# Sparse selection of an encoder layer: outputs kept in PSUM, two buffers of kept weights, the count above by a further pass

### Which function is being tuned?

```python
Q = src @ Qp_w.T + Qp_b
K = src @ Kp_w.T + Kp_b
V = src @ Vp_w.T + Vp_b
QK = jnp.einsum('bqr,bkr->bqk', Q, K) / math.sqrt(R)
aw = jax.nn.softmax(QK, axis=-1)
kk = max(1, int(s * 0.2))
topv, topi = jax.lax.top_k(aw, kk)
sparse_attn = jnp.zeros_like(aw).at[bi, si, topi].set(topv)
sparse_attn = sparse_attn / (jnp.sum(sparse_attn, axis=-1, keepdims=True) + 1e-09)
sparse_output = jnp.einsum('bqk,bkd->bqd', sparse_attn, V)
sig = jax.nn.sigmoid(lam)
fused = sig * dense_output + (1.0 - sig) * sparse_output
x = _layernorm(src + fused, ln1_g, ln1_b)
```

### What does the change do?

The sparse outputs of the eight tiles stay in three PSUM tiles (three, three and two outputs), and V gets a column of ones, so that each output carries its row's sum. Kept weights, their transposes in PSUM and in SBUF have two buffers each, and TensorE multiplies tile t-1 with V after it has transposed tile t. The search gets a 31st pass, which counts what lies above the final threshold, in place of the count in the selection. The marks are bfloat16, the count and row sum are no longer taken in the selection's operations, and two operations become one. The dense part and the input are added before the selection, and the outputs are scaled and added after it, bank by bank.

```diff
@@ -31,7 +31,9 @@
 BY_SIGN = TPB - BY_MASK
 HIGH_BITS = [1 << (13 - k) for k in range(14)] + [1]
 LOW_BITS = [1 << (15 - k) for k in range(16)]
-PASSES = len(HIGH_BITS) + len(LOW_BITS)
+PASSES = len(HIGH_BITS) + len(LOW_BITS) + 1
+SUMMED = P + 1
+PER_BANK = 3
 
 
 DEPTH, HEADS, DH = 6, 16, 64
@@ -90,7 +92,7 @@
         V_ONES = [sb(f"V_ONES{i}", [P, TPB, 2, 32]) for i in range(2)]
         SPARSE_Q = sb("SPARSE_Q", [RANK, SEQ])
         SPARSE_K = sb("SPARSE_K", [RANK, SEQ])
-        SPARSE_V = sb("SPARSE_V", [P, TPB, P])
+        SPARSE_V = sb("SPARSE_V", [P, TPB, SUMMED])
         WEIGHTS = sb("WEIGHTS", [P, TPB, SEQ])
         WEIGHT_SUM = sb("WEIGHT_SUM", [P, TPB])
         NEG_SCORE_MAX = sb("NEG_SCORE_MAX", [P, TPB])
@@ -108,18 +110,20 @@
         SIGN_BASE = sb("SIGN_BASE", [P, BY_SIGN])
         SIGN_BIAS = sb("SIGN_BIAS", [P, BY_SIGN])
         MISSING = sb("MISSING", [P, TPB])
-        KEPT_SUM = sb("KEPT_SUM", [P, TPB])
         DENOM = sb("DENOM", [P, TPB])
         DENOM_INV = sb("DENOM_INV", [P, TPB])
         MAX_HALF = sb("MAX_HALF", [P, 2, TPB, 2])
         NEG_MAX = sb("NEG_MAX", [P, 2, TPB])
         NEG_MAX_ROWS = sb("NEG_MAX_ROWS", [P, TPB, P], BF16)
         PROBS_T = sb("PROBS_T", [P, 8, SEQ])
-        TIED, TIE_RANK, ABOVE, KEPT = (PROBS_T[:, i, :] for i in range(4))
-        KEPT_T = PROBS_T[:, 4, :].rearrange("p (t d) -> p t d", t=TPB)
+        KEPT = [PROBS_T[:, i, :] for i in range(2)]
+        KEPT_T = [PROBS_T[:, 2 + i, :].rearrange("p (t d) -> p t d", t=TPB) for i in range(2)]
+        TIE_RANK = PROBS_T[:, 4, :]
         PROBS_T_BF = PROBS_T[:, :, :].rearrange("p i s -> p (i s)").bitcast(BF16).rearrange("p (i s) -> p i s", s=SEQ)
         SIGNS = PROBS_T_BF[:, 0:BY_SIGN, :]
         IS_ABOVE = PROBS_T_BF[:, 10:10 + BY_MASK, :]
+        TIED, TAKEN = PROBS_T_BF[:, 10, :], PROBS_T_BF[:, 11, :]
+        IS_KEPT = [PROBS_T_BF[:, 12 + i, :] for i in range(2)]
         OUT_T = sb("OUT_T", [P, 512])
         SUM_INV = sb("SUM_INV", [P, 2, 2, 4])
         CONTEXT = sb("CONTEXT", [P, TPB, P])
@@ -136,13 +140,15 @@
         PS_OUT = pb("PS_OUT", [P, 512])
         PS_TR = pb("PS_TR", [P, 512])
         PS_TR_BF = PS_TR[:, :].bitcast(BF16)
+        SUMS_IN = [PS_MAX[0], PS_MAX[1], PS_OUT]
+        sparse_out = lambda t: SUMS_IN[t // PER_BANK][:, SUMMED * (t % PER_BANK):SUMMED * (t % PER_BANK) + SUMMED]
 
 
 
 
         names = """loaded zeroed var rstd xn xT_ps xT_ready q_ps split parts_stored pack0 pack1 pack2 s_ps s_ready v_ps
             v_ready ss_ps ssm_ready e_ready v9 mx_ps mx_red nm mt_ps qm st_ps exp pv_ps oe ot_ps ctx cT_ps
-            cT_ready dense_ps w_ready wT_ps wT_ready sp_ps r1 x1 x1T_ps x1T_ready h_ps h_ready ff_ps lam_e
+            cT_ready dense_ps mixed kept wT_ps wT_ready sp_ps x1 x1T_ps x1T_ready h_ps h_ready ff_ps lam_e
             sig key high_done low_key sign_cut sign_sum low_done above above_ps xout""".split()
         S = {n: sem(n) for n in names}
         LOADS = 14
@@ -225,11 +231,13 @@
                 for j in range(BY_SIGN):
                     nth += 1
                     e.wait_ge(S["sign_sum"], nth)
-                    x = cut(j, SIGN_NEED[:, j:j + 1], LOW_BITS[k], LOW_BITS[k + 1] if k < 15 else 0)
-                    if k < 15:
-                        x.then_inc(S["sign_cut"], 1)
+                    cut(j, SIGN_NEED[:, j:j + 1], LOW_BITS[k], LOW_BITS[k + 1] if k < 15 else 1).then_inc(S["sign_cut"], 1)
             e.drain()
-            e.tensor_scalar(TH_LOW[:, BY_MASK:], SIGN_BASE[:, :], -1.0, 0.5, ALU.mult, ALU.add).then_inc(S["low_done"], 1)
+            e.tensor_scalar(TH_LOW[:, BY_MASK:], SIGN_BASE[:, :], -1.0, 0.5, ALU.mult, ALU.add)
+            e.wait_ge(S["sign_sum"], nth + BY_SIGN)
+            e.tensor_tensor(SIGN_NEED[:, :], SIGN_NEED[:, :], SIGN_SUM[:, :], ALU.subtract)
+            e.drain()
+            e.tensor_scalar(MISSING[:, BY_MASK:], SIGN_NEED[:, :], 0.5, None, ALU.mult).then_inc(S["low_done"], 1)
 
         @block.gpsimd
         def _(e):
@@ -244,6 +252,7 @@
             e.drain()
             for s in range(2):
                 e.memset(V_ONES[s][:, :, :, AD:AD + 1], 1.0)
+            e.memset(SPARSE_V[:, :, P:], 1.0)
             e.drain().then_inc(S["zeroed"], 1)
             for b in range(BATCH):
                 pool_rstd(e, b, 0)
@@ -412,17 +421,23 @@
                 x.then_inc(S["dense_ps"], 1)
 
                 pe_counts(e, b)
-                for t in range(TPB):
-                    e.wait_ge(S["w_ready"], b * TPB + t + 1)
-                    for k in range(TPB):
-                        x = e.transpose(PS_WIDE[0][:, P * k:P * k + P], KEPT[:, P * k:P * k + P], IDENT[:, :])
-                    x.then_inc(S["wT_ps"], 1)
-                    e.wait_ge(S["wT_ready"], b * TPB + t + 1)
+                for t in range(TPB + 1):
+                    if t < TPB:
+                        n = b * TPB + t
+                        e.wait_ge(S["kept"], n + 1)
+                        if t == 1:
+                            e.wait_ge(S["mixed"], b + 1)
+                        if t >= 2:
+                            e.wait_ge(S["wT_ready"], n - 1)
+                        for k in range(TPB):
+                            x = e.transpose(PS_WIDE[t % 2][:, P * k:P * k + P], KEPT[t % 2][:, P * k:P * k + P], IDENT[:, :])
+                        x.then_inc(S["wT_ps"], 1)
                     if t >= 1:
-                        e.wait_ge(S["r1"], b * TPB + t)
-                    for k in range(TPB):
-                        x = e.matmul(PS_OUT[:, 0:P], KEPT_T[:, k, :], SPARSE_V[:, k, :], start=(k == 0), stop=(k == TPB - 1))
-                    x.then_inc(S["sp_ps"], 1)
+                        e.wait_ge(S["wT_ready"], b * TPB + t)
+                        for k in range(TPB):
+                            x = e.matmul(sparse_out(t - 1), KEPT_T[(t - 1) % 2][:, k, :], SPARSE_V[:, k, :],
+                                         start=(k == 0), stop=(k == TPB - 1))
+                        x.then_inc(S["sp_ps"], 1)
 
                 e.wait_ge(S["x1"], b + 1)
                 for t in range(TPB):
@@ -496,7 +511,7 @@
                     e.wait_ge(S["v_ps"], b * 2 + i + 1)
                     v = PS_WIDE[i][:, :].rearrange("p (t x) -> p t x", t=4)
                     e.activation(V_DENSE[:, 4 * i:4 * i + 4, :, :].rearrange("p t h d -> p t (h d)"), v[:, :, 0:P], ACT.Copy)
-                    e.activation(SPARSE_V[:, 4 * i:4 * i + 4, :], v[:, :, P:2 * P], ACT.Copy)
+                    e.activation(SPARSE_V[:, 4 * i:4 * i + 4, 0:P], v[:, :, P:2 * P], ACT.Copy)
                     e.drain().then_inc(S["v_ready"], 1)
                 for t in range(TPB):
                     e.wait_ge(S["ssm_ready"], b * TPB + t + 1)
@@ -511,8 +526,11 @@
                 e.activation(CONTEXT_T[:, :, :].rearrange("p t d -> p (t d)"), PS_WIDE[0][:, :], ACT.Copy).then_inc(S["cT_ready"], 1)
                 act_signs(e, b)
                 for t in range(TPB):
-                    e.wait_ge(S["wT_ps"], b * TPB + t + 1)
-                    e.activation(KEPT_T[:, :, :].rearrange("p t d -> p (t d)"), PS_WIDE[0][:, :], ACT.Copy)\
+                    n = b * TPB + t
+                    e.wait_ge(S["wT_ps"], n + 1)
+                    if t >= 2:
+                        e.wait_ge(S["sp_ps"], n - 1)
+                    e.activation(KEPT_T[t % 2].rearrange("p t d -> p (t d)"), PS_WIDE[t % 2][:, :], ACT.Copy)\
                         .then_inc(S["wT_ready"], 1)
                 e.wait_ge(S["x1T_ps"], b + 1)
                 e.activation(NORM_OUT_T[:, :], PS_WIDE[0][:, :], ACT.Copy).then_inc(S["x1T_ready"], 1)
@@ -563,6 +581,8 @@
                 e.drain()
                 e.scalar_tensor_tensor(TH_LOW[:, m], STEP[:, m], float(LOW_BITS[k]), TH_LOW[:, m], ALU.mult, ALU.add)
                 e.drain()
+            count(PASSES - 1, TH_LOW, 1)
+            e.tensor_tensor(MISSING[:, m], NEED[:, m], COUNT[:, m], ALU.subtract)
             e.wait_ge(S["low_done"], b + 1)
             e.tensor_copy(THRESHOLD[:, :], TH_HIGH[:, :])
             e.tensor_copy(THRESHOLD_LOW[:, :], TH_LOW[:, :])
@@ -676,40 +696,38 @@
                     e.tensor_scalar(EXP_BIAS[:, t:t + 1], NEG_SCORE_MAX[:, t:t + 1], RANK ** -0.5, None, ALU.mult).then_inc(S["ssm_ready"], 1)
                 dense(b)
                 dve_search(e, b)
+                e.wait_ge(S["dense_ps"], b + 1)
+                e.scalar_tensor_tensor(MIXED[:, :, :].rearrange("p t d -> p (t d)"), PS_WIDE[1][:, :], SIGMOID[:, 2:3],
+                                       X_NORM[:, :, :].rearrange("p t d -> p (t d)"), ALU.mult, ALU.add).then_inc(S["mixed"], 1)
                 for t in range(TPB):
+                    n = b * TPB + t
                     th = THRESHOLD[:, t:t + 1].bitcast(F32)
-                    e.tensor_scalar(ABOVE[:, :], WEIGHTS[:, t, :], th, 0.0, ALU.is_gt, ALU.add, accum_out=COUNT[:, t:t + 1])
-                    e.tensor_scalar(TIED[:, :], WEIGHTS[:, t, :], th, None, ALU.is_equal)
```

(42 more changed lines are left out.)

### What does the profiler show before the change?

How to read it: one execution, slowest core, us unless ns; L and a number is a source line. 1 busy time by engine, 2 the same in 40 slices (tenths; PEclk the granted TensorE clock), 3 DMA queues, 4 the chain that set the end, 5 groups by cost and what they waited for, 6 DMA issues and landing times.

```text
span 6938.4 us, 190904 instructions
## 1 busy us (share of the span) xinstructions
PE 5252.8 (76%) x76530; PEld 3497.9 (50%) x76725; DVE 5191.8 (75%) x8552; ACT 3451.4 (50%) x5364; POOL 2396.4 (35%) x2357
## 2 busy tenths in 40 slices
PE   7754874586478636888888888888888888888887
PEld 2143224313321434666666656666666566666665
DVE  5674657576656657888888878888888788878887
ACT  3561464156225704555555555555555555555554
POOL 1040013002100404444444444444444444444444
PEclk7886797688668968999999999999999999999998
DMA  1000000000000002222222222222222222222222
GB/s 40 8 1 10 14 6 1 16 12 2 1 19 10 1 0 68 54 55 56 70 56 54 58 66 54 55 56 70 56 55 56 65 56 55 58 69 55 55 56 76
DMA packets 261800, 281.98 MB, mean 41 GB/s; under 512 B 132171, under 2 KB 147493, under 8 KB 259878
## 3 DMA queue, kind: packets, MB, share of 16 engines
q1 hardware_dynamic: 260902, 269.26, 15.3%
HBM read 36.93 MB, written 8.39 MB: 7 GB/s over the span
## 4 chain that ended last, share of the span: by engine, by line
PE 28%; DVE 13%; issue 10%; POOL 6%; DVEq 3%; ACT 2%; POOLq 0%; DMA 0%; SPq 0%; ACTq 0%
PE b_PS_QK L883 7%; PE b_PS_TR L980 3%; PE b_PS_MIX L1014 3%; PE b_PS_ATT L913 3%; POOL b_TURN_COS L1349 2%; PE b_PS_MIX L1001 2%; PE b_PS_ATT L952 2%; DVE b_TURN_COS L1182 2%; DVE b_ATT_OUT L1242 2%; PE b_PS_MIX L928 2%; DVE b_SQUARE_SUM L1169 2%; POOL b_INV_NORM L1342 2%; POOL b_RSTD L1355 2%; PE b_PS_TR L938 1%; DVEq L1240 1%
## 5 line engine op out<-in xcount | busy, mean ns | idle before, releaser
L1342 POOL TENSOR_TENSOR b_INV_NORM<-b_SQUARE_SUM,b_NHALF 128x16 f32<-128x16 f32 x391 | 1148.3, 2937 | 57.4
L883 PE MATMUL b_PS_QK<-b_Wqkv,b_TILE_T 128*128 128x512 f32 x1564 | 858.3, 676 | 121.4 <-DVE b_TURN_COS L1182 104.0
L608 DVE TENSOR_REDUCE a_MAX_HALF<-a_PS_MAX 128x1 f32<-128x512 f32 x1024 | 642.9, 684 | 246.9 <-PE a_PS_MAX L279 228.2
L483 ACT ACTIVATE a_PROBS_T<-a_PS_WIDE 128x1024 f32<-128x1024 f32 x512 | 513.0, 1025 | 554.0 <-PE a_PS_WIDE L301 551.2
L1340 POOL TENSOR_SCALAR b_SQUARE_SUM<-b_SQUARE_SUM 128x16 f32<-128x16 f32 x391 | 98.4, 252 | 1892.9 <-DVE b_SQUARE_SUM L1169 1892.9
L1103 ACT ACTIVATE b_PROBS<-b_SHIFTED 128x1024 f32<-128x1024 f32 x194 | 205.0, 1057 | 892.3 <-DVE b_SHIFTED L1220 892.3
L279 PE MATMUL a_PS_MAX<-a_K_PACK,a_Q_PACK 64*128 64x512 bf16 x1024 | 429.4, 441 | 182.2 <-DVE a_MAX_HALF L608 165.7
L1169 DVE TENSOR_REDUCE b_SQUARE_SUM<-b_SQUARES 128x16 f32<-128x1024 f32 x391 | 467.2, 1195 | 120.2 <-ACT b_SQUARES L1074 120.0
L1074 ACT ACTIVATE b_SQUARES<-b_PS_QK 128x1024 f32<-128x1024 f32 x391 | 401.8, 1028 | 263.2 <-PE b_PS_QK L883 263.2
L913 PE MATMUL b_PS_ATT<-b_K_T,b_Q_T 64*32 64x64 f32 x24832 | 334.4, 232 | 235.4 <-issue 234.2
L1192 DVE TENSOR_TENSOR b_TURN_SIN<-b_PS_QK,b_ROPE 128x512 f32<-128x512 f32 x782 | 499.6, 680 | 0.7
(11 more groups left out here) (200 smaller groups left out, 11415.6 us busy)
## 6 DMA issues: line engine op xcount, KB each, us to landing
b_V_WINDOWS<-b_V_ROWS SPq DMA_DIRECT2D x1170, 128.0 KB, 2.4
b_V_WINDOWS<-b_V_ROWS SPq DMA_DIRECT2D x780, 64.0 KB, 2.0
b_Wqkv<-wqkv_dram SPq DMA_DIRECT2D x7, 1024.0 KB, 5.2
b_SHIFTED_IN<-b_H SPq DMA_DIRECT2D x197, 32.0 KB
b_SHIFTED_IN<-b_H SPq DMA_DIRECT2D x197, 31.8 KB
b_MID<-b_MID SPq DMA_DIRECT2D x194, 31.8 KB
parts_dram<-a_QK_PARTS SPq DMA_DIRECT2D x24, 256.0 KB, 2.3
a_Q_PACK<-parts_dram SPq DMA_DIRECT2D x384, 16.0 KB
```

Of the source, the lines that this page charges most:

```text
L483: e.activation(PROBS_T[:, u % 8, :], PS_WIDE[u % 2][:, :], ACT.Exp, scale=AD ** -0.5).then_inc(S["exp"], 1)
L608: e.tensor_reduce(MAX_HALF[:, a, qt, h:h + 1], PS_MAX[h][:, :], AX.X, ALU.max).then_inc(S["mx_red"], 1)
L883: x = e.matmul(PS_QK[:, 512 * j:512 * j + 512], TILE_T[s][:, :], Wqkv[:, col:col + 512], start=True, stop=True)
L1342: e.tensor_tensor(INV_NORM[:, i, :], SQUARE_SUM[:, i, :], NHALF[:, :], ALU.pow).then_inc(S["rn_ready"], 1)
```

### How fast was the old version?

| | before |
|---|---|
| median of 3 runs | 6949.14 us (6945.2 to 6956.86) |
| the profiled execution's own time | 6940.26 us |
| span of the profile | 6938.4 us |
| PE busy | 5252.8 us (76%) |
| DVE busy | 5191.8 us (75%) |
| ACT busy | 3451.4 us (50%) |
| POOL busy | 2396.4 us (35%) |
| mean granted TensorE clock | 0.874 |

### What was expected?

VectorE was taken to set the selection's pace, at about 7.1 us a tile. A gain of 244 us less 18 for the counting pass left 226: 6949 - 226 = about 6725 us, range 6700 to 6760.

### Faster or slower?

Change in run time: -4.3%.

The changed kernel took 6641.66 us (median of 4 runs, 6613.46 to 6681.23) against 6947.17 us of the kernel before (4 runs): a ratio of 0.9567, with a 95% interval of 0.9504 to 0.9631. It is 305.5 us faster, where 224 were forecast against the time given.

A forecast was written before the change was run, and what follows sets the result against it.

The forecast's parts named there:

- VectorE and TensorE took turns: In each batch's end selection, the engines alternate: 15.64 us a tile, 6.9 of it VectorE waiting for TensorE's work.
- the wait would go: In the selection, overlapping tiles removes VectorE's wait: about 7.1 us a tile, gaining 61 us a batch, 244 in all.
- VectorE would set the pace: In the selection, VectorE needs about 7.1 us a tile with gaps against TensorE's 5.75: a narrow margin.
- bf16 operands would bring nothing: In VectorE's selection operations, bf16 operands bring no gain: equality 0.75, scan 2.28, three-operand passes 1.28 us each.
- The price of the counting pass: One more counting pass per batch, on the path: 4.5 us a batch, 18 us in all.
- Stage A, the encoder, as a whole: Over four batches, the selection's gain of 244 us less the counting pass's 18: net 226 us.
- the sum took everything behind the encoder as unchanged: The total was 6949 - 226 = about 6725 us, with no term for the local attention after the encoder.

### Why was the prediction right in the encoder and wrong in the whole?

The kernel became 305.5 us faster by the medians (6947.17 to 6641.66 us), and its time lies below the whole forecast range of 6700 to 6760 us. The main cause is the overlap in the encoder's sparse selection: with TensorE's product with V put back into VectorE's way, and all else of the change kept, the kernel took 6818.41 us instead of 6635.84 beside it, and VectorE waited 193 us for the product. The shorter chain of operations brought about 49 us more: with the overlap alone undone a tile took 14.1 us, where it had taken 15.6. The second cause, not foreseen, is that the change moved TensorE's program: the kernel before with 160 useless matmuls ahead of its first batch, which move the later program by the same 320 instructions, took 6862.37 us instead of 6930.55.

- **That VectorE and TensorE took turns, and that the wait would go: right.** A tile fell from 15.64 to 7.05 us; about 7.1 was forecast from five operations with their gaps. From the first operation of a batch's selection to the layer norm's first it was 127.6 us before and is 64.4 after, plus 1.2 for the dense part, which now stands ahead: 62 us a batch gained where 61 were forecast.
- **That VectorE would set the pace: right, by more than thought.** TensorE's transposes and product took 1.97 + 3.33 = 5.3 us of a tile's 7.05, 1.10 + 3.59 in the next, and VectorE's idle time ahead of the product was 3.1 us over all 32 tiles. That bf16 operands would bring nothing was right too: scan 2292 ns after 2281, the three-operand pass 1284 as before, equality 747 after 749.
- **The price of the counting pass: a little too high.** It was sized by ScalarE's three signs and GpSimd behind them, 4.5 us a batch. VectorE's own pass sets it: in the last batch GpSimd's last operation ended at 2238.0 us, while VectorE began the extra pass at 2239.80 and went on behind it at 2243.37. That is 3.6 us, 14 us in all.
- **Stage A, the encoder, as a whole: close.** 226 us were forecast; the pair of traces shows 2602.0 - 2351.9 = 250, and with the second trace of the changed kernel (2369.1) 233. The selections gained 248 us with the moved dense part and the extra pass cost 14, which makes 234; the remaining difference lies in searches that vary from trace to trace, 722 us in one trace of the changed kernel and 735 in the other, at the same program.
- **The step that failed: the sum took everything behind the encoder as unchanged.** 6949 - 226 leaves the six layers of local attention, 4335 us or 62% of the span, at their old time, because no line of them changes. They took 4262 us, and 4249 in the second trace. Had this stage stayed at its old time, the changed kernel would have taken about 6641.66 + 74 = 6716 us, by an estimate from the first pair of traces, inside the range. The instructions are the same; what changed is the place of TensorE's. The matmuls and weight loads of the extra pass move its program for the local attention by 320 instructions. At fixed places of that program TensorE stops for about 2 us with no other engine to wait for, and behind some stops its clock falls: one stretch of 3.94 us behind a stop of 2.64 us was granted 0.58, where the same work without the stop had 1.00, and its four matmuls of 512 columns took 3.13 us instead of 1.96. A pass of the loop has eight rounds; the move took the stops out of two of them (22.0 and 23.3 us before, 19.2 and 19.4 after), brought a third from 24.3 to 21.6 and put some into others (23.5 to 26.5 in one), 175.6 to 172.8 us for a pass. In sum TensorE is busy 58 us less and idle 16 us less. Moved by 512 instructions in all, the changed kernel had the stops where the kernel before has them, 4331 us in this stage and 6713.96 us in all.

What stops TensorE is shown by the place and by the fetches of its program. The shift of 320 moved a stop in round 1 from matmul 126 to 94, by 32 matmuls with their weight loads, 64 instructions; a shift of 512 moved none. So the places recur every 256 instructions, or a part of that. In the second trace of the changed kernel the stops of one pass of the loop in the score and value matmuls, the jump left out, lie 512, 2304, 2560, 3328 and 5120 instructions of TensorE behind the first, whole multiples of 256. The page has a queue for instructions that moved 655 packets and 10.73 MB in the kernel before, 16.4 KB a packet, and the trace has the start and length of each. The stop of 2.64 us in round 0 of the kernel before began at 3358.13 us; a packet of this queue started at 3358.42 and landed at 3359.38, and TensorE went on at 3360.76. In 173 of the 192 stops in score and value matmuls of the kernel before (150 of 167 after) a packet had landed 1.15 to 1.65 us before TensorE went on, which restart times shifted at will show in 6% of cases; in all others, nearly all of them at the loop's jump, it was 1.1 to 2.2 us.

The Trainium skill, in "Runtime: NRT & Kernel Launch", section "Instruction fetch mechanics", says that an engine's program is streamed in blocks of 16 KiB, 256 instructions, and that crossing into the next is mostly hidden. The first agrees with these numbers; the second holds here for the larger part alone: 568 packets landed in the local attention of the kernel before, about 23 for the 5670 instructions of TensorE in a pass (256 fits this, 128 doesn't), and TensorE had 211 stops of over 0.6 us there that no other engine explains, about 2 us each. So the stops are waits for the next block of TensorE's program. Why some crossings in the small matmuls stop it and others don't is open.

### What carries over to other kernels?

Where two engines take turns on a tile, price the turn from the trace, give both sides of it two buffers and let the second engine run a tile behind: the exposed turns of 6.9 us were worth 193 us here, the operations saved about 49. When a program of unrolled stages is followed by a loop of many small matmuls, an edit that adds or removes TensorE instructions ahead of it can move the loop's stops, here by 68 to 78 us, about 1%, either way. So compare stages, not totals, and before a gain of one per cent is put down to an edit, run the kernel with the same number of idle instructions instead.

### What did the runs show of the hardware that was not expected?

- Useless work made a kernel faster: 160 small matmuls ahead of the first batch, 68 us less in all, since stage B's stops fell elsewhere (4258 us against 4335).
- Three programs with TensorE's stage B at the same place modulo 256 took 4249, 4254, 4258 and 4262 us for it in four traces, two at the other place 4331 and 4335: the program's place explains this stage to some 15 us.
- In most of its stops TensorE went on about 1.4 us after a 16.4 KB packet of the instruction queue had landed, and the loop's 17 jumps back cost it 1.6 to 2.2 us each in the kernel before.
- A product with 129 columns costs hardly more than one with 128: 3.81 us for a tile's sixteen matmul records where TensorE and VectorE take turns as before, against 3.78.
